# A graph layer over sorted edges: messages weighted before the product and formed without a transpose

## The chip, the cores and the metric

The kernel runs on one core of a Trainium2 chip. The metric is device time in microseconds, the median of several runs. Engines: PE is TensorE's matmuls and PEld its weight loads, DVE is VectorE, ACT is ScalarE, POOL is GpSimd, SP is SyncE.

## The reference

A message-passing layer over 12,500 nodes and 400,000 edges, sorted by `dst`. In the kernel the gather goes by `dst` and the sum by `src`.

```python
h = relu(layernorm(x)) @ W_in2f.T
Wij = (smu(f_ij @ W_f1.T + b_f1) @ W_f2.T + b_f2) * rcut_ij[:, None]
agg = segment_sum(h[idx_j] * Wij, idx_i)           # idx_j = dst, idx_i = src
out = x + smu(agg @ W_o1.T + b_o1) @ W_o2.T + b_o2
# smu(x) = ((1 + a) x + (1 - a) x erf(mu (1 - a) x)) / 2, a = 0.01, mu = 2.5
```

## The kernel before

The edges are cut into 784 units of 512 (four tiles of 128 edges; `TILES_U` is 4). The units run in ten rounds (`SIZES`). Within a round each edge's message, a row of 128 numbers and a key, is scattered to DRAM into the bucket of its source node (112 buckets). One round later the buckets are read back and summed by one-hot matmuls in TensorE, beside the next round's units. At the end (the last 110 us) the output layers run over all nodes.

Five engines each have their own program over the same steps ("beats"), written out by hand, and wait for each other by semaphores that count units. A step n works on several units at once; `has(k)` and `at(k)` mean the unit n-k:

- PE: first layer of unit n (`filter1`, L1198, into `p_z`), bucket sums (`bucket_sum`, L1252), transpose of unit n-2 (`turn`, L1209, `hg` into `p_m`), rank of unit n-1 among its buckets (`rank`, L1224 and L1240, into `p_pos`), the target rows h[dst] of unit n-1 (`targets`, L1218, one-hot times a window of h in three bf16 parts, into `p_h`), filter of unit n-1 (`filter2`, L1203, into `p_w`).
- ACT: gelu of unit n (L703), key and weighting of unit n-2 (L707, L719: `p_m` times edge weight into `msg`), copy of the target rows of unit n-1 (L713, `p_h` into `hg`), limits (L726, L727).
- DVE: one-hots for a bucket sum (L1025), the activation's second half (L975), one-hots for targets and buckets (L979, L984), places in the bucket of unit n-1 (`places`, L999, from `p_pos`), adding a bucket sum (L1038), row numbers (`row_numbers`, L1010), and last `product_of` of unit n-1 (L991: (`p_w` + bias) times `hg`, into `hg`).
- POOL: four scatters (L584) of unit n-2, each of 128 rows, once row numbers, key and message are there.
- SP issues the loads of attributes, `dst`, windows of h and buckets.

Before the change features lie on the partitions in `p_w`, `p_h` and `hg`, and edges on the partitions only after the transpose; the edge weight is a factor per edge and is applied after it. `msg` and `row_idx` have four slots (`RING`), `hg` two buffers. In the order of PE's program the transpose stands ahead of rank, targets and filter:

```python
if st.has(2):
    turn(st.at(2), st.v(2))
if st.has(1):
    rank(...); targets(...); filter2(...)
```

Of the kernel before, what the change touches and what calls it, by code (L numbers as in the profile page):

```python
# [84 lines left out]
def build(nc, n_nodes, n_edges, n_real, F, R, t):  # L85
# [47 lines left out]
    with ctx:  # L133
# [27 lines left out]
        bias_w = sb("bias_w", [F, 1])  # L161
# [48 lines left out]
        with ExitStack() as ahead_only:  # L210
# [17 lines left out]
        p_w = ps("p_w", [F, TILES_U, LANES])  # L228
        p_h = ps("p_h", [F, TILES_U, LANES])
        p_m = ps("p_m", [LANES, TILES_U, F])  # L230
        p_u = [p_w, p_h]
# [24 lines left out]
        s_cast = sem("s_cast")  # L256
        s_limit, s_last = sem("s_limit"), sem("s_last")
# [20 lines left out]
        s_z, s_gelu, s_smu, s_w, s_pick, s_ph, s_hg, s_prod, s_turn, s_msg, s_key = (  # L278
            sem(n) for n in ("s_z", "s_gelu", "s_smu", "s_w", "s_pick", "s_ph", "s_hg", "s_prod", "s_turn", "s_msg", "s_key"))
# [13 lines left out]
        N_LD = 5  # L293
# [102 lines left out]
        def beats(eng, step, tail=True):  # L396
# [7 lines left out]
            for c in range(SEG_LAG + n_groups + TAIL_MORE if tail else 2):  # L404
                step(Beat(rounds, None, c))
# [14 lines left out]
        def _(sp):  # L420
# [38 lines left out]
            sp.dma_start(bias_w[:, :], t["biases"][0, 0, :].unsqueeze(1)).then_inc(s_w_f2, 16)  # L459
# [5 lines left out]
            for dst, src in ((w_o1[:, :], t["w_o1T"]), (w_o2[:, :], t["w_o2T"]),  # L465
                             (bias_o1[:, :], t["biases"][0, 1, :].unsqueeze(1)),
                             (bias_o2[:, :], t["biases"][0, 2, :].partition_broadcast(NODE_P)),
                             (bias_f2[:, :], t["biases"][0, 0, :].partition_broadcast(LANES))):
# [82 lines left out]
        def _(pool):  # L551
# [36 lines left out]
            def step(st):  # L588
                if st.opens(2) and st.has(2):
                    if 0 < st.rnd_of(2) < BUFS:  # L590
                        pool.wait_ge(s_zero[st.rnd_of(2)], 16 * BUCKETS)
                    if st.rnd_of(2) >= BUFS:
                        pool.wait_ge(s_seg, first_item[st.rnd_of(2) - BUFS + 1])
                if st.i is None and st.rnd == 0 and st.c == mid_step:
                    pool.wait_ge(s_zero[0], 16 * BUCKETS)
                if st.has(2):
                    n = st.at(2)
                    scatter(n, st.ring(2), TILES_U if n.i is not None else max(0, min(TILES_U, real_tiles - n.base * TILES_U)))
# [29 lines left out]
        def _(act):  # L628
# [771 lines left out]
```

## Time and profile before

| | us |
|---|---|
| median of 3 runs | 5579.22 |
| lowest, highest | 5545.98, 5605.46 |
| the profiled execution | 5579.22 |
| its span in the profile | 5577.0 |

| engine | busy us | share of the span | instructions |
|---|---|---|---|
| PE | 4184.2 | 75% | 23774 |
| PEld | 2798.9 | 50% | 23774 |
| DVE | 3472.6 | 62% | 11848 |
| ACT | 2174.3 | 39% | 7302 |
| POOL | 3037.6 | 54% | 3173 |

The mean granted TensorE clock is 0.886 of full speed. A busy engine is one that works on an instruction; waits, branches and the issue of DMAs by SP and ACT aren't counted. The ends of matmuls are modelled in the profile. "remote" and "another core or an unknown queue" are the profile's words for a wait whose end it can't put down to an instruction; with one core there is no other core.

### The profile page before, as it was taken

Reading aid. Unit: us, or ns where it says so; the run is one execution under the profiler, and the core shown is the slowest. Engines: PE = TensorE matmul, PEld = TensorE weight load, DVE = VectorE, ACT = ScalarE, POOL = GpSimd, SP = SyncE. Lnnn points to the kernel's source line nnn. Section 1 sums busy time; section 2 is a strip of 40 time slices with the busy share of each in tenths; the row PEclk is TensorE's granted clock in tenths of the full one; section 3 lists DMA queues with packets and bytes.
Section 4 is the critical chain, followed back from the end, with each engine's and each line's share of the span. In section 5 each row is a group of like instructions: output and inputs, shape, how many; then the busy total and the mean of one; then the engine's idle time right before and its main releaser. Section 6 shows DMA issues by size and latency. Waiting matters only on the chain.

```text
span 5577.0 us, 97190 instructions
## 1 busy us (share of the span) xinstructions
PE 4184.2 (75%) x23774; PEld 2798.9 (50%) x23774; DVE 3472.6 (62%) x11848; ACT 2174.3 (39%) x7302; POOL 3037.6 (54%) x3173
## 2 busy tenths in 40 slices
PE   6666667777677777777777787787777887887788
PEld 3344334444454445444454455554555565555557
DVE  6555556565665556665656666666666666666667
ACT  4555434333333333333333333333333333333333
POOL 4545555555555555555555555555555555555553
PEclk8878879998988889988989999988888988988889
DMA  6444434444444334433434444444444455554446
GB/s 179 114 125 126 124 112 140 137 137 134 138 127 115 115 112 119 123 115 115 120 114 120 126 139 141 141 144 126 122 125 126 148 153 138 149 152 132 131 141 195
DMA packets 459545, 737.14 MB, mean 132 GB/s; under 512 B 87168, under 2 KB 255466, under 8 KB 459104
## 3 DMA queue, kind: packets, MB, share of 16 engines
q1 hardware_dynamic: 291606, 461.44, 30.7%
q0 software_dynamic: 100000, 206.60, 11.1%
q10 hardware_dynamic: 67626, 65.48, 3.6%
q8 instruction: 129, 2.11, 0.2%
q14 instruction: 184, 1.51, 0.1%
HBM read 465.36 MB, written 267.82 MB: 131 GB/s over the span
## 4 chain that ended last, share of the span: by engine, by line
another core or an unknown queue 32%; PE 26%; issue 16%; DVE 12%; ACT 10%; ACTq 2%; DMA 1%; DVEq 0%; SPq 0%
PE p_h L1218 5%; PE p_m L1209 5%; PE p_seg L1252 4%; ACT msg L719 4%; PE p_w L1203 4%; PE p_z L1198 4%; DVE hg L991 3%; DVE product L999 3%; ACT hg L713 2%; PE p_pos L1240 2%; DVE onehot L984 1%; PE p_pos L1224 1%; ACT place_max L726 1%; ACTq L682 1%
## 5 line engine op out<-in xcount | busy, mean ns | idle before, releaser
L584 POOL DMA_INDIRECT sorted_rows<-msg,row_idx x3125 | 2997.2, 959 | 2457.0 <-DVE row_idx L1010 1038.0
L999 DVE CUSTOM_DVE_ANT_0 product<-onehot,p_pos,start_at 128x112 bf16<-128x112 bf16 x3136 | 849.2, 326 | 973.2 <-remote 896.1
L719 ACT ACTIVATE msg<-p_m,weight 128x128 f32<-128x128 f32 x3136 | 893.3, 368 | 1401.9 <-remote 900.3
L1209 PE MATMUL p_m<-ident,hg 128*128 128x128 f32 x3136 | 578.8, 314 | 1073.0 <-DVE hg L991 845.3
L1252 PEld LDWEIGHTS p_seg<-seg_hot,seg 128*128 128x128 f32 x8288 | 1063.3, 195 | 431.4 <-issue 426.4
L1252 PE MATMUL p_seg<-seg_hot,seg 128*128 128x112 f32 x8288 | 1076.6, 278 | 87.6 <-issue 76.7
L1209 PEld LDWEIGHTS p_m<-ident,hg 128*128 128x128 f32 x3136 | 392.5, 158 | 1276.9 <-DVE hg L991 824.8
L1198 PE MATMUL p_z<-attr,w_f 128*128 128x512 f32 x1568 | 872.0, 639 | 147.7 <-issue 78.5
L991 DVE SCALAR_TENSOR_TENSOR hg<-p_w,bias_w,hg 128x512 f32<-128x512 f32 x784 | 587.9, 750 | 587.8 <-remote 285.3
L1203 PE MATMUL p_w<-act,w_f 128*128 128x512 f32 x1568 | 941.1, 685 | 10.6 <-issue 5.8
L703 ACT ACTIVATE gelu<-p_z 128x512 f32<-128x512 f32 x784 | 473.4, 604 | 1096.8 <-remote 692.8
L975 DVE SCALAR_TENSOR_TENSOR act<-p_z,gelu 128x512 f32<-128x512 f32 x784 | 538.3, 687 | 456.4 <-issue 290.3
L1218 PE MATMUL p_h<-pick,win 128*128 128x512 bf16 x2352 | 777.4, 446 | 14.9 <-issue 13.5
L713 ACT COPY hg<-p_h 128x512 f32<-128x512 f32 x784 | 464.9, 593 | 746.4 <-remote 537.8
L1198 PEld LDWEIGHTS p_z<-attr,w_f 128*128 128x128 f32 x1568 | 317.9, 212 | 634.0 <-issue 507.4
L1025 DVE SCALAR_TENSOR_TENSOR seg_hot<-seg,p_iota 128x560 f32<-128x560 f32 (+2 forms) x700 | 582.0, 837 | 11.9 <-DMA ends<-ends 6.4
L984 DVE TENSOR_TENSOR onehot<-p_iota,node_l 128x448 bf16<-128x448 f32 x784 | 482.2, 615 | 0.0
L1203 PEld LDWEIGHTS p_w<-act,w_f 128*128 128x128 f32 x1568 | 357.5, 228 | 176.3 <-issue 75.0
L1240 PE MATMUL p_pos<-onehot,before 128*128 128x112 bf16 x3136 | 326.0, 234 | 7.2 <-issue 7.2
L1224 PE MATMUL p_pos<-onehot,not_before 128*128 128x112 bf16 x3136 | 322.5, 233 | 1.5 <-issue 1.5
L1218 PEld LDWEIGHTS p_h<-pick,win 128*128 128x128 bf16 x2352 | 221.8, 111 | 145.5 <-issue 76.1
L979 DVE TENSOR_SCALAR pick<-ends,win_row 128x512 bf16<-128x512 uint16 x784 | 284.5, 363 | 0.0
(114 smaller groups left out, 2188.6 us busy)
## 6 DMA issues: line engine op xcount, KB each, us to landing
seg<-sorted_rows SPq DMA_DIRECT2D x448, 322.5 KB
seg<-sorted_rows SPq DMA_DIRECT2D x196, 516.0 KB
ends<-ends SPq DMA_DIRECT2D x392, 256.0 KB
sorted_rows<-msg,row_idx POOLq DMA_INDIRECT x3125
sorted_rows<-zero_rows ACTq DMA_DIRECT2D x336, 129.0 KB
win<-h SPq DMA_DIRECT2D x392, 96.0 KB
attr<-in_attrT SPq DMA_DIRECT2D x392, 80.0 KB
seg<-sorted_rows SPq DMA_DIRECT2D x56, 387.0 KB
```

Of the source, the lines that this page charges most:

```text
L584: pool.indirect_dma_start(out=sorted_rows[:, :], out_offset=bass.IndirectOffsetOnAxis(ap=row_idx[:, slot, k:k + 1], axis=0), in_=msg[:, sl ...
L713: act.copy(hg[:, v, :, :], p_h[:, :, :]).then_inc(s_hg, 1)
L719: last = act.activation(msg[:, slot, k, 0:F], p_m[:, k, :], ACT.Copy, scale=weight[:, bass.ds(n.value(TILES_U, k), 1)])
L975: dve.scalar_tensor_tensor(act1[:, v, :], p_z[:, :], SMU_L, gelu[:, v, :], ALU.mult, ALU.add).then_inc(s_smu, 1)
L991: dve.scalar_tensor_tensor(hg[:, v, :, :], p_w[:, :, :], bias_w[:, :], hg[:, v, :, :], ALU.add, ALU.mult).then_inc(s_prod, 1)
L999: last = dve.tensor_tensor_reduce(out=product[:, k, :], in0=onehot[:, slot, k, :], in1=p_pos[:, 0:BUCKETS], scale=1.0, scalar=start_at[:, ...
L1025: dve.scalar_tensor_tensor(seg_hot[:, it.slot, 0:n, :], seg[:, it.slot, 0:n, F:F + 1].to_broadcast([LANES, n, NODE_P]), -float(LANES * (it ...
L1198: pe.matmul(p_z[:, :], w_f1[:, :], attr[:, q, v * UNIT:(v + 1) * UNIT], start=True, stop=True).then_inc(s_z, 1)
L1203: pe.matmul(p_w[:, :, :].rearrange("f k e -> f (k e)"), w_f2[:, :], act1[:, v, :], start=True, stop=True).then_inc(s_w, 1)
L1209: last = pe.transpose(p_m[:, k, :], hg[:, v, k, :], ident[:, :])
L1218: last = pe.matmul(p_h[:, :, :].rearrange("f k e -> f (k e)"), win[:, q, part * F:(part + 1) * F], pick[:, v, :], start=(part == 0), stop= ...
L1252: last = pe.matmul(out, seg[:, it.slot, l * it.tiles + k, 0:F], seg_hot[:, it.slot, l * it.tiles + k, :], start=(k == 0), stop=(k == it.ti ...
```

## The change

Edges lie on the partitions from the start, so there is no transpose. The filter of a unit is eight f32 matmul instructions whose stationary operand is a 128-edge piece of `act1`, instead of two over all 512 edges, and the target rows are twelve bf16 matmuls with a piece of the one-hot stationary, instead of three. ScalarE no longer copies `p_h` plainly: it writes it times the edge weight into `hg`. The bias of the filter is copied by ScalarE into the PSUM bank first (two banks `p_w`, in turn), and the filter adds onto it; `bias_f2` is loaded as a row for that. VectorE multiplies `p_w` by `hg` straight into `msg`. Key and scatter belong to unit n-1 of a step instead of n-2. At the start eight small matmuls write to the two banks.

```diff
-            def take_targets(n, v):
+            def weigh(n, v):
                 wait_for(act, s_ph, n, 1, 1)
-                wait_for(act, s_turn, n, 1, -1)
-                act.copy(hg[:, v, :, :], p_h[:, :, :]).then_inc(s_hg, 1)
-
-            def weigh(n, slot):
-                wait_for(act, s_turn, n, 1, 1)
-                wait_for(act, s_scat[slot], n.over(RING), 16 * TILES_U)
+                wait_for(act, s_msg, n, 1, -1)
                 for k in range(TILES_U):
-                    last = act.activation(msg[:, slot, k, 0:F], p_m[:, k, :], ACT.Copy, scale=weight[:, bass.ds(n.value(TILES_U, k), 1)])
-                last.then_inc(s_msg, 1)
+                    last = act.activation(hg[:, v, k, :], p_h[:, k, :], ACT.Copy, scale=weight[:, bass.ds(n.value(TILES_U, k), 1)])
+                last.then_inc(s_hg, 1)
...
+            def add_to_bias(n, v):
+                if n.i is None and n.base == 0:
+                    act.wait_ge(s_bank, 1)
+                wait_for(act, s_msg, n, 1, -1)
+                act.copy(p_w[v][:, :, :], bias_f2[:, :].unsqueeze(1).to_broadcast([LANES, TILES_U, F])).then_inc(s_bias, 1)
...
                 if st.has(1):
-                    take_targets(st.at(1), st.v(1))
+                    weigh(st.at(1), st.v(1))
+                    keys(st.at(1), st.ring(1), st.rnd_of(1))
                 if st.has(0):
...
                     limits(st.at(), st.ring(), st.rnd)
+                    add_to_bias(st.at(), st.v())
...
-            def product_of(n, v):
+            def message(n, v, slot):
                 wait_for(dve, s_hg, n, 1, 1)
                 wait_for(dve, s_w, n, 1, 1)
-                dve.scalar_tensor_tensor(hg[:, v, :, :], p_w[:, :, :], bias_w[:, :], hg[:, v, :, :], ALU.add, ALU.mult
-                                         ).then_inc(s_prod, 1)
+                wait_for(dve, s_scat[slot], n.over(RING), 16 * TILES_U)
+                dve.tensor_tensor(msg[:, slot, :, 0:F], p_w[v][:, :, :], hg[:, v, :, :], ALU.mult).then_inc(s_msg, 1)
...
             def filter2(n, v):
                 wait_for(pe, s_smu, n, 1, 1)
-                wait_for(pe, s_prod, n)
-                pe.matmul(p_w[:, :, :].rearrange("f k e -> f (k e)"), w_f2[:, :], act1[:, v, :], start=True, stop=True).then_inc(s_w, 1)
-
-            def turn(n, v):
-                wait_for(pe, s_prod, n, 1, 1)
-                wait_for(pe, s_msg, n)
+                wait_for(pe, s_bias, n, 1, 1)
                 for k in range(TILES_U):
-                    last = pe.transpose(p_m[:, k, :], hg[:, v, k, :], ident[:, :])
-                last.then_inc(s_turn, 1)
+                    last = pe.matmul(p_w[v][:, k, :], act1[:, v, k * LANES:(k + 1) * LANES], w_f2[:, :],
+                                     start=False, stop=(k == TILES_U - 1), skip_group_check=True)
+                last.then_inc(s_w, 1)
...
                 wait_for(pe, s_pick, n, 1, 1)
                 wait_for(pe, s_hg, n)
-                for part in range(PARTS):
-                    last = pe.matmul(p_h[:, :, :].rearrange("f k e -> f (k e)"), win[:, q, part * F:(part + 1) * F], pick[:, v, :],
-                                     start=(part == 0), stop=(part == PARTS - 1))
+                for k in range(TILES_U):
+                    for part in range(PARTS):
+                        last = pe.matmul(p_h[:, k, :], pick[:, v, k * LANES:(k + 1) * LANES], win[:, q, part * F:(part + 1) * F],
+                                         start=(part == 0), stop=(part == PARTS - 1))
                 last.then_inc(s_ph, 1)
...
                 for it in st.items(1):
                     bucket_sum(it)
-                if st.has(2):
-                    turn(st.at(2), st.v(2))
```

In POOL's `step` every 2 becomes a 1 (`scatter(st.at(1), ...)`).

## Rows read from the trace of the kernel before

**Rows 1.** By stage: window; us; busy us (instructions) of PE, PEld, DVE, ACT, POOL; clock; DMA share; GB/s.

```profile
60.00:790.00 730.00, 495.80 (x2273) 279.15 (x2271) 412.55 (x1580) 346.77 (x1105) 403.09 (x420) 0.81 0.45 122
790.00:1570.00 780.00, 552.16 (x3163) 361.51 (x3163) 468.61 (x1639) 302.47 (x1017) 430.05 (x450) 0.93 0.46 135
...
3136.00:5465.00 2329.00, 1855.66 (x10979) 1285.65 (x10978) 1517.92 (x5057) 878.65 (x3040) 1290.35 (x1345) 0.89 0.47 137
```

**Rows 2.** Waits of POOL: engine, line waited for, releaser: us in total, times, longest.

```profile
POOL sorted_rows L584 <- DVE row_idx L1010: 1038.0, 286, 6.3
POOL sorted_rows L584 <- issue: 928.6, 2709, 27.8
POOL sorted_rows L584 <- ACT msg L719: 486.7, 129, 7.6
...
POOL sorted_rows L584 <- ACT msg L707: 3.7, 1, 3.7
```

**Rows 3.** Timeline, one cycle: start, us, engine, line, operation, out<-in, count [idle before <-releaser].

```profile
3015.97 0.95 POOL L584 DMA_INDIRECT sorted_rows<-msg,row_idx  x1 [3.89 <-DVE row_idx L1010]
...
3016.38 0.66 PE L1209 MATMUL p_m<-ident,hg 128*128 128x128 f32 x4 [1.23 <-DVE hg L991]
...
3017.17 1.14 ACT L719 ACTIVATE msg<-p_m,weight 128x128 f32<-128x128 f32 x4 [0.76 <-issue]
...
3017.27 0.81 PE L1218 MATMUL p_h<-pick,win 128*128 128x512 bf16 x3
...
3017.91 1.02 PE L1203 MATMUL p_w<-act,w_f 128*128 128x512 f32 x2
...
3018.71 0.33 DVE L999 CUSTOM_DVE_ANT_0 product<-onehot,p_pos,start_at 128x112 bf16<-128x112 bf16 x1 [0.34 <-PE p_pos L1240]
...
3019.63 1.26 PE L1252 MATMUL p_seg<-seg_hot,seg 128*128 128x112 f32 x10
...
3020.18 0.58 ACT L713 COPY hg<-p_h 128x512 f32<-128x512 f32 x1 [1.87 <-remote]
...
3021.70 0.75 DVE L991 SCALAR_TENSOR_TENSOR hg<-p_w,bias_w,hg 128x512 f32<-128x512 f32 x1 [1.52 <-remote]
...
3023.20 0.36 PE L1240 MATMUL p_pos<-onehot,before 128*128 128x112 bf16 x4
...
3024.46 0.60 ACT L703 ACTIVATE gelu<-p_z 128x512 f32<-128x512 f32 x1 [3.41 <-remote]
3024.80 0.95 POOL L584 DMA_INDIRECT sorted_rows<-msg,row_idx  x1 [0.30 <-issue]
...
3027.53 0.33 DVE L999 CUSTOM_DVE_ANT_0 product<-onehot,p_pos,start_at 128x112 bf16<-128x112 bf16 x1 [0.95 <-remote]
3027.54 1.14 ACT L719 ACTIVATE msg<-p_m,weight 128x128 f32<-128x128 f32 x4 [2.38 <-remote]
...
3028.66 0.17 DVE L1010 TENSOR_TENSOR row_idx<-place,place_max 128x4 int32<-128x4 f32 x1
...
3029.18 0.75 DVE L991 SCALAR_TENSOR_TENSOR hg<-p_w,bias_w,hg 128x512 f32<-128x512 f32 x1 [0.36 <-ACT hg L713]
...
3029.58 0.95 POOL L584 DMA_INDIRECT sorted_rows<-msg,row_idx  x1 [3.82 <-DVE row_idx L1010]
```

**Rows 4.** Timeline, the cycle before that one: POOL's first scatter and the release.

```profile
3002.29 0.95 POOL L584 DMA_INDIRECT sorted_rows<-msg,row_idx  x1 [3.87 <-DVE row_idx L1010]
...
3013.92 0.33 DVE L999 CUSTOM_DVE_ANT_0 product<-onehot,p_pos,start_at 128x112 bf16<-128x112 bf16 x1 [0.26 <-remote]
3013.93 1.14 ACT L719 ACTIVATE msg<-p_m,weight 128x128 f32<-128x128 f32 x4 [1.68 <-remote]
```

**Rows 5.** Groups of instructions: line, operation, shapes, count | busy us, mean ns | idle before.

```profile
L1252 PE MATMUL p_seg<-seg_hot,seg 128*128 128x112 f32 x8288 | 1076.6, 278 | 87.6 <-issue 76.7 <-DVE agg L1038 9.4
...
L1240 PE MATMUL p_pos<-onehot,before 128*128 128x112 bf16 x3136 | 326.0, 234 | 7.2 <-issue 7.2
...
L1133 DVE TENSOR_TENSOR x_out<-p_pos,x_out 112x512 f32<-112x512 f32 x14 | 9.5, 680 | 0.7 <-PE p_pos L1271 0.7
```

More of the change, by code:

```diff
@@ L227, in build @@
         p_z = ps("p_z", [LANES, BANK])
[L228 to L231, printed above, removed]
+        p_w = [ps(f"p_w{v}", [LANES, TILES_U, F]) for v in range(2)]
+        p_h = ps("p_h", [LANES, TILES_U, F])
         p_pos = ps("p_pos", [LANES, BANK])
@@ L403, in beats @@
                             step(Beat(rnd, i, c))
-            for c in range(SEG_LAG + n_groups + TAIL_MORE if tail else 2):
+            for c in range(SEG_LAG + n_groups + TAIL_MORE if tail else 1):
                 step(Beat(rounds, None, c))
@@ L588, in step @@
             def step(st):
[L589 to L593, printed above, removed]
+                if st.opens(1) and st.has(1):
+                    if 0 < st.rnd_of(1) < BUFS:
+                        pool.wait_ge(s_zero[st.rnd_of(1)], 16 * BUCKETS)
+                    if st.rnd_of(1) >= BUFS:
+                        pool.wait_ge(s_seg, first_item[st.rnd_of(1) - BUFS + 1])
                 if st.i is None and st.rnd == 0 and st.c == mid_step:
                     pool.wait_ge(s_zero[0], 16 * BUCKETS)
-                if st.has(2):
-                    n = st.at(2)
-                    scatter(n, st.ring(2), TILES_U if n.i is not None else max(0, min(TILES_U, real_tiles - n.base * TILES_U)))
+                if st.has(1):
+                    n = st.at(1)
+                    scatter(n, st.ring(1), TILES_U if n.i is not None else max(0, min(TILES_U, real_tiles - n.base * TILES_U)))
             def add_bias(g, turn):
@@ L1054, in step @@
                     row_numbers(st.at(1), st.v(1), st.ring(1))
-                    product_of(st.at(1), st.v(1))
+                    message(st.at(1), st.v(1), st.ring(1))
                     smu(st.at(), st.v())
@@ L1074, in step @@
                     row_numbers(st.at(1), st.v(1), st.ring(1))
-                    product_of(st.at(1), st.v(1))
+                    message(st.at(1), st.v(1), st.ring(1))
                 if st.rnd == 0 and st.i is None and st.c == 2:
@@ L1186, in first_layer @@
                 last.then_inc(s_hm, 1)
+            for v in range(2):
+                for k in range(TILES_U):
+                    last = pe.matmul(p_w[v][:, k, :], ident_bf[:, :], ident_bf[:, :], start=(k == 0), stop=(k == TILES_U - 1))
+            last.then_inc(s_bank, 1)
             transpose_nodes(0)
@@ L1216, in targets @@
                 wait_for(pe, s_hg, n)
[L1217 to L1219 removed]
+                for k in range(TILES_U):
+                    for part in range(PARTS):
+                        last = pe.matmul(p_h[:, k, :], pick[:, v, k * LANES:(k + 1) * LANES], win[:, q, part * F:(part + 1) * F],
+                                         start=(part == 0), stop=(part == PARTS - 1))
                 last.then_inc(s_ph, 1)
@@ L1329, in everywhere @@
                     for k in range(TILES_U):
-                        pe.matmul(p_m[:, k, :], ident[:, :], bias_f2[:, :], start=(k == 0), stop=False)
+                        pe.matmul(p_w[0][:, k, :], ident[:, :], bias_f2[:, :], start=(k == 0), stop=False)
                     for k in range(TILES_U):
-                        last = pe.matmul(p_m[:, k, :], act1[:, 0, k * LANES:(k + 1) * LANES], w_f2[:, :],
+                        last = pe.matmul(p_w[0][:, k, :], act1[:, 0, k * LANES:(k + 1) * LANES], w_f2[:, :],
                                          start=False, stop=(k == TILES_U - 1))
```

34 lines of the change are left out of this document (16 added, 18 removed).

## The prediction

> **What bounds the kernel now.** I read four views: the busy times of the engines by stage, the waits of POOL, the timeline of one full cycle with a second one as a check, and the groups of instructions. The stages [rows 1] say that no engine's busy time sets the pace. Four scatters are one unit, so 420, 450 and 1345 scatters in 730, 780 and 2329 us are 6.95, 6.93 and 6.93 us per unit. The first stage has no bucket sums and the others have them; TensorE's granted clock is 0.81 in the first and 0.93 in the second; the pace is the same. Per unit of the last stage PE is busy 5.5 us, VectorE 4.5, ScalarE 2.6. The one thing that is alike everywhere is POOL's scatters, so I follow them.
>
> POOL's waits [rows 2] account for the main part of the span: 2709 short pauses of 0.34 us between scatters (928.6 us), and 416 restarts after a real wait (286 + 129 + 1), which cost 1038.0 + 486.7 + 3.7 = 1528 us, 3.67 us each. With the scatters' own 3125 x 0.96 us that is 5450 us. About 781 units in 416 runs means some 365 runs of eight scatters (two units) and some 51 of four. The page names row_idx as the releaser of most; in the timeline it ends 0.15 us after the message, so both are near.
>
> The timeline [rows 3] shows one such run of eight. POOL starts at 3015.97, issues its last scatter at 3024.80 and starts again at 3029.58: a cycle of 13.61 us. The reader is to see what happens to TensorE's results meanwhile. The second rank (L1240) is issued at 3023.20 and drawn as ended at 3023.56, but VectorE, which waits for it, starts at 3027.53; ScalarE starts L719 in the same instant, on the transpose. In the check [rows 4] both came at 3013.93, 11.6 us after POOL's start at 3002.29, and here too it is 11.6 us. So **TensorE's results reach the others late while POOL's scatters are being worked off**. Inside the run they arrive one by one: transpose +1.2 us after POOL's start (L719 at 3017.17), rank +2.7, target rows +4.2, filter +5.7 (L991), first layer +8.5 (L703), and everything else together at +11.6, about 1.4 us per scatter. The Trainium skill (Perfetto Trace Analysis, Tensor Engine Instruction) says that a matmul's end is an estimate in the profile and that the propagation of its semaphore isn't shown; the trace agrees, since the 4.0 us from 3023.56 to 3027.53 stand in no TensorE row.
>
> POOL's restart is then a chain: release at 3027.54, weighting in ScalarE 1.14, and 0.90 until the scatter's start at 3029.58. The wait is long because the message of unit n needs **seven** arrivals counted from POOL's start: transpose (of the unit before), rank, targets, filter of unit n, then the first layer and bucket sum of a later one, and only then the transpose of unit n.
>
> **The change, part by part.**
> - *turn goes.* The transpose is 0.66 us of PE per unit [rows 3], and one of six arrivals per step goes with it. In PE's order it also stood ahead of rank, targets and filter and waited for the product; nothing in PE now waits for VectorE's product of the unit before.
> - *Targets and filter in pieces.* Twelve bf16 matmuls of 128 columns instead of three of 512, and eight f32 ones instead of two. Four L1240 pieces of 112 columns take 0.36 us together against 0.234 for one [rows 3, 5]: about 0.05 apart, so twelve of 128 columns take 0.7 to 0.8 us, against 0.81 now. Ten L1252 pieces take 1.26 with 0.278 for one: 0.11 apart, so eight take 1.1 to 1.2 against 1.02. The other bound, with no overlap, is 12 x 0.234 + 8 x 0.278 = 5.0 us instead of 1.8. The rows of the same form lie at the low end, so I take PE at -0.6 us per unit, which is worth nothing by itself: PE waits anyway.
> - *ScalarE.* The copy (0.58) goes and the bias copy into PSUM comes, same size the other way; taken at 0.6, bounds 0.3 (half, as nothing shows a PSUM write of this size) and 1.2. The weighting, 1.14, moves from the end of the chain to between targets and product. The bias copy is last in its step and waits for a message two units back, long done; behind it stands only the next step's gelu. The p_h bank is freed by 1.14 instead of 0.58, of no consequence at 6.9 us per unit.
> - *VectorE.* The product (0.75) becomes a tensor_tensor, 0.68 by L1133 [rows 5]. It takes over the wait for the scatter slot, four units back; row_numbers just ahead of it waited for that already. Bound: 0 to -0.1.
> - *Lag.* Scatter of unit n-1 instead of n-2: the last step is saved, 7 us. Start-up gains eight small matmuls, under 1 us, beside the first loads.
>
> **The sum.** What counts is the arrival on which POOL restarts. After the change, from POOL's start with unit c, PE's order is first layer, bucket sum, rank, targets, filter; so the filter of unit c+2 is the **fifth** arrival. (That of c+1 is produced before or just at POOL's start, and its message comes a VectorE step of 4.5 us after that of c, less the 0.75 that POOL takes to start: 4 us in, before the first four scatters are out at 5.05.) Three cases:
> - A: it takes the fifth place, +8.5 us. Product 0.7 and start 0.75 to 0.9 end before the eight scatters are worked off at 11.6, so the cycle is about 11.5 us, 2.1 less than 13.6.
> - B: the first place (+1.2) is too early for the first layer to use, and the filter comes with the release. 11.6 + 0.7 + 0.75 = 13.0, a saving of 0.6.
> - C: the targets come with the release too. 11.6 + 1.14 + 0.7 + 0.75 = 14.2, a loss of 0.6.
>
> I take A for 0.45 of the cycles, B for 0.4, C for 0.15: 0.95 + 0.24 - 0.09 = 1.1 us, times 365 cycles = 400 us. Runs of four scatters I leave as they are. 5579 - 400 is **5180 us**. The profiled execution is the median run (5579.22; span 5577.0), the runs spread over 5546 to 5605, so about 1% is what a measurement of this kernel can tell from no change.
>
> **The rivals.**
> 1. *Every cycle is A, or runs grow beyond eight.* The floor is how fast scatters are worked off: 11.6 / 8 = 1.45 us, 5.8 per unit, 784 x 5.8 + 130 for start and end = 4680 us. For it: VectorE's 4.5 us would allow it. Against: a longer run has no release in it. Chance 0.10 for under 4780.
> 2. *The whole chain falls into the gap (slower).* If rank, targets and filter all arrive with the release, VectorE's places come before the product: from 3027.53 to the end of row_idx at 3028.83, product start 3029.18, end about 3029.9, scatter 3030.7 instead of 3029.58 [rows 3]. That is +1.1 x 416 = +460 us, 6040 us. The old order hid this chain behind the older unit's transpose; the new one has no older unit in stock. It decides once fewer than about three arrivals pass in a run; in the two cycles read four or five did. If half the cycles go so and half like B, nothing changes. Chance 0.12 for a clear loss, 0.08 for no change.
> 3. *Small matmuls make TensorE the bound.* Without overlap the pieces add 3.2 us and the transpose takes 0.7 away: 5.5 + 2.5 = 8.0 us per unit, 6400 us. With half the overlap missing it is 6.4 us per unit and still below today's 6.9, where the rival begins to decide. The Trainium skill (Perfetto Trace Analysis, Matmuls) calls larger matmuls more efficient than smaller ones, and by its page TensorE: Matmul & The Clock Gate (Back-to-back issue gap), 81 ns against 131 ns in a stream, the targets would cost an estimated 12 x 0.081 - 3 x 0.131 = 0.6 us more per unit. The rows speak against the case: L1240's own pieces run 0.05 apart. Chance 0.04.
> 4. *The change does nothing*, as POOL is held by something else, a landing or a bucket load. Then time stays at 5570. Against it: the release falls 11.6 us after the start in both cycles, and its readers are readers of TensorE. Chance 0.03.
>
> **How the numbers follow.** The forecast, a mix of A and B with some C, has 0.63; its own range is 4780 (nearly all A) to 5500 (B with C). Rival 1 gives 0.10, rival 2 0.20, rival 3 0.04, rival 4 0.03. Faster by over 1% (under 5523): 0.63 + 0.10 = 0.73. Within 1%: 0.08 + 0.03 = 0.11. Slower: 0.12 + 0.04 = 0.16. The range reaches from 4780 to 5640 and leaves out rival 1's lower part and the clear losses, about 2 in 10.
>
> **What would show it.** In the new trace: POOL's restarts cost 2.2 to 3.0 us each instead of 3.67, with about as many or somewhat fewer; the last wait before a restart is the product's for the filter; the release still comes 11.6 us after the start of a run of eight; PE's busy time per unit falls slightly. If most restarts follow places and weighting that begin in the same instant, rival 2 is right. If the pieces stand 0.1 us or more apart for targets, rival 3. The prediction fails if the number of arrivals within a run isn't what limits, for instance if runs of four become the rule: each such run pays a release and a restart for one unit, 5.8 + 0.7 + 0.8 = 7.3 us per unit, more than now.

## The result and the profile after

| | before | after |
|---|---|---|
| median us | 5578.68 | 5767.89 |
| lowest, highest | 5545.98, 5605.46 | 5755.56, 5774.13 |
| span of the profiled execution | 5577.0 | 5749.3 |

The ratio is 1.034, 95% interval 1.030 to 1.038: the kernel became 3.4% slower where 7% faster was forecast, and the time lies outside the range.

The busy times of the engines on the page of the kernel after:

```profile
PE 4327.1 (75%) x32406; PEld 3547.2 (62%) x32406; DVE 3410.0 (59%) x11848; ACT 2118.5 (37%) x7302; POOL 3038.4 (53%) x3173
```

TensorE has 8,632 instructions more (784 units times 9 for targets, 6 for the filter and 4 fewer for the transpose is 8,624, and eight at the start), for only 143 us more of busy time. The same three stages as in [rows 1], with the same columns:

```profile
60.00:790.00 730.00, 467.08 (x3396) 368.04 (x3395) 400.21 (x1572) 340.52 (x1101) 395.63 (x412) 0.76 0.44 122
790.00:1570.00 780.00, 585.38 (x4214) 475.64 (x4213) 442.40 (x1569) 276.34 (x973) 413.66 (x433) 0.79 0.46 129
3136.00:5465.00 2329.00, 1809.65 (x14188) 1501.04 (x14188) 1427.88 (x4888) 832.16 (x2945) 1253.82 (x1306) 0.88 0.46 133
```

The scatters in these windows are 412, 433 and 1306 where they were 420, 450 and 1345. The last gives 7.13 us per unit instead of 6.93. The loss is spread over the whole run, and the clock isn't its cause. The mean granted clock did fall, from 0.886 to 0.83, and in the second stage from 0.93 to 0.79, but in the last stage it is 0.88 for 0.89 and 2.9% fewer scatters fit all the same. Two versions below also run at a lower clock than their counterpart and are faster: `a1_one_part` (0.805) than the kernel after, `b6_whole` (0.865) than the kernel before (0.87 to 0.88 beside it).

The largest waits after, and all those of POOL's scatters (engine, line waited for, releaser: us, times, longest):

```profile
ACT hg L711 <- remote: 2804.8, 378, 12.0
POOL sorted_rows L581 <- DVE msg L992: 1739.1, 482, 5.7
DVE product L999 <- remote: 1356.7, 306, 8.8
POOL sorted_rows L581 <- issue: 881.4, 2641, 22.4
DVE msg L992 <- ACT hg L711: 448.8, 146, 6.6
...
POOL sorted_rows L581 <- PE p_seg L1253: 7.0, 2, 4.6
```

Against [rows 2] there are 484 restarts of 3.61 us instead of 416 of 3.67: 1746 us instead of 1528, +218. The short pauses fell by 47. The sum, +171, accounts for the difference of the spans, 172. So the restarts carry the loss. Counted over the whole trace, with a run of scatters ending where POOL idles for over 1 us, it is the runs of eight that got longer: 315 with a mean cycle of 13.80 us before, 323 with 14.32 after. Runs of four are about as many (70 and 76) and as long (7.30 and 7.34 us). The releaser is now the message, and behind it stands ScalarE's weighting, which waited 2805 us for the target rows.

One cycle of the timeline, to be held against [rows 3]:

```profile
3009.46 0.96 POOL L581 DMA_INDIRECT sorted_rows<-msg,row_idx  x1 [2.67 <-DVE msg L992]
...
3010.94 1.26 PE L1253 MATMUL p_seg<-seg_hot,seg 128*128 128x112 f32 x10
...
3012.24 0.36 PE L1241 MATMUL p_pos<-onehot,before 128*128 128x112 bf16 x4
...
3012.43 0.83 PE L1219 MATMUL p_h<-win,pick 128*128 128x128 bf16 x12
...
3013.10 1.11 PE L1208 MATMUL p_w<-w_f,act 128*128 128x128 f32 x8
...
3014.95 1.14 PE L1253 MATMUL p_seg<-seg_hot,seg 128*128 128x112 f32 x7
...
3016.54 0.35 PE L1253 MATMUL p_seg<-seg_hot,seg 128*128 128x112 f32 x1 [0.45 <-issue]
...
3017.95 0.38 PE L1253 MATMUL p_seg<-seg_hot,seg 128*128 128x112 f32 x2 [1.06 <-issue]
...
3017.98 0.33 DVE L999 CUSTOM_DVE_ANT_0 product<-onehot,p_pos,start_at 128x112 bf16<-128x112 bf16 x1 [3.16 <-remote]
...
3018.30 0.96 POOL L581 DMA_INDIRECT sorted_rows<-msg,row_idx  x1 [0.30 <-issue]
...
3021.03 1.14 ACT L711 ACTIVATE hg<-p_h,weight 128x128 f32<-128x128 f32 x4 [9.29 <-remote]
...
3022.20 0.69 DVE L992 TENSOR_TENSOR msg<-p_w,hg 128x512 f32<-128x512 f32 x1 [2.84 <-ACT hg L711]
...
3023.80 0.96 POOL L581 DMA_INDIRECT sorted_rows<-msg,row_idx  x1 [4.54 <-DVE msg L992]
```

TensorE issued the targets at 3012.43; they are drawn as ended at 3013.26. ScalarE, which had been idle for 9.29 us, sees them at 3021.03. That is 11.57 us after POOL's start at 3009.46 and 2.7 us after the last scatter was issued. Then come the weighting, 1.14, the product, 0.69, and POOL starts at 3023.80: a cycle of 14.34 us. The rank, issued just before the targets, was still seen inside the run (3017.98). The instant 3021.03, at which everything held becomes visible together, is called the release. Behind 3014.95, TensorE itself issues in small lots with gaps of 0.45 to 1.06 us that no other engine explains; that its queue backs up is a reading of these gaps.

### The profile page after: what moved, and what is told of

It reads as the page before. It is cut to its first block and busy times, and to the rows that moved or that the text cites. A ratio compares the mean times of both kernels' runs of the same rounds, so it can differ in the third digit from the quotient of the medians.

```text
span 5749.3 us, 112809 instructions
## 1 busy us (share of the span) xinstructions
PE 4327.1 (75%) x32406; PEld 3547.2 (62%) x32406; DVE 3410.0 (59%) x11848; ACT 2118.5 (37%) x7302; POOL 3038.4 (53%) x3173
## 5 line engine op out<-in xcount | busy, mean ns | idle before, releaser
L711 ACT ACTIVATE hg<-p_h,weight 128x128 f32<-128x128 f32 x3136 | 894.7, 370 | 3102.5 <-remote 2804.8
L1253 PE MATMUL p_seg<-seg_hot,seg 128*128 128x112 f32 x8288 | 1275.6, 298 | 337.3 <-issue 318.7
L1208 PE MATMUL p_w<-w_f,act 128*128 128x128 f32 x6272 | 1144.1, 327 | 223.2 <-issue 215.2
L1208 PEld LDWEIGHTS p_w<-w_f,act 128*128 128x128 f32 x6272 | 983.2, 233 | 240.2 <-issue 237.9
L1219 PE MATMUL p_h<-win,pick 128*128 128x128 bf16 x9408 | 826.9, 250 | 293.3 <-ACT hg L711 210.9
L992 DVE TENSOR_TENSOR msg<-p_w,hg 128x512 f32<-128x512 f32 x784 | 539.0, 688 | 736.0 <-ACT hg L711 448.8
L1219 PEld LDWEIGHTS p_h<-win,pick 128*128 128x128 bf16 x9408 | 700.7, 114 | 326.1 <-issue 319.8
L1225 PEld LDWEIGHTS p_pos<-onehot,not_before 128*128 128x128 bf16 x3136 | 254.3, 110 | 450.6 <-issue 438.5
L725 ACT COPY p_w<-bias_f 128x512 f32<-128x512 f32 x784 | 477.9, 610 | 0.0
L1241 PEld LDWEIGHTS p_pos<-onehot,before 128*128 128x128 bf16 x3136 | 232.2, 111 | 64.3 <-issue 64.1
```

The source lines that it names most:

```text
L711: last = act.activation(hg[:, v, k, :], p_h[:, k, :], ACT.Copy, scale=weight[:, bass.ds(n.value(TILES_U, k), 1)])
L992: dve.tensor_tensor(msg[:, slot, :, 0:F], p_w[v][:, :, :], hg[:, v, :, :], ALU.mult).then_inc(s_msg, 1)
L1208: last = pe.matmul(p_w[v][:, k, :], act1[:, v, k * LANES:(k + 1) * LANES], w_f2[:, :], start=False, stop=(k == TILES_U - 1), skip_group_ch ...
L1219: last = pe.matmul(p_h[:, k, :], pick[:, v, k * LANES:(k + 1) * LANES], win[:, q, part * F:(part + 1) * F], start=(part == 0), stop=(part ...
L1225: last = pe.matmul(p_pos[:, 0:BUCKETS], not_before[:, :], onehot[:, slot, k, :], start=False, stop=False, skip_group_check=True)
L1241: last = pe.matmul(p_pos[:, 0:BUCKETS], before[:, :], onehot[:, slot, k, :], start=False, stop=False, skip_group_check=True)
```

## The experiments

Every version was timed beside the kernel before. Before took 5567 to 5579 us in some sessions (the expectations say calls) and 5710 to 5733 in others, so only ratios are set side by side. **Theory M**: while scatters are worked off, the other engines get to see TensorE's finished matmuls only slowly, by their number, not by results (A, the prediction) nor by TensorE's work or the instant of issue (T).

**Pieces alone, and fewer of them.** `b1_pieces` puts only the pieces into the kernel before:

```diff
-                pe.matmul(p_w[:, :, :]..., w_f2[:, :], act1[:, v, :], start=True, stop=True).then_inc(s_w, 1)
+                for k in range(TILES_U):
+                    last = pe.matmul(p_w[:, k, :], w_f2[:, :], act1[:, v, k * LANES:(k + 1) * LANES], start=True, stop=True)
+                last.then_inc(s_w, 1)
...
+                for k in range(TILES_U):
+                    for part in range(PARTS):
+                        last = pe.matmul(p_h[:, k, :], win[:, q, part * F:(part + 1) * F], pick[:, v, k * LANES:(k + 1) * LANES], ...)
```

> The kernel before with its order, layout and transpose, but the target rows cut into twelve matmuls of 128 columns instead of three of 512 and the filter into four f32 matmuls (eight instructions) instead of one (two). Same results. Theory M: transpose 4, rank 8, targets 12 is 24 matmuls, so targets or filter come with the end of the run, and the chain filter, product, transpose, weighting falls into the gap: 5.2 to 5.8 us of gap instead of 3.8, 5900 to 6300 us. Rivals A and T: the results have the same number and nearly the same issue times, 5560 to 5640.

Measured: 6175.90 us, ratio 1.109 (1.107 to 1.111), the largest loss of all. Its page:

```profile
PE 4359.6 (71%) x35534; PEld 3776.7 (61%) x35534; DVE 3465.5 (56%) x11848; ACT 2204.1 (36%) x7302; POOL 3035.2 (49%) x3173
```

The same sums are computed and nothing else changed. TensorE's busy time grew by 175 us and the time by 609.

`a1_one_part` takes from the kernel after two of the three bf16 parts of the targets (it leaves out the lower parts of h):

```diff
-                    for part in range(PARTS):
-                        last = pe.matmul(p_h[:, k, :], pick[...], win[:, q, part * F:(part + 1) * F], ...)
+                    last = pe.matmul(p_h[:, k, :], pick[:, v, k * LANES:(k + 1) * LANES], win[:, q, 0:F], start=True, stop=True)
```

> The changed kernel with the first of the three bf16 parts of the target rows alone: four matmuls per unit for the targets instead of twelve (the two lower parts of h are left out). Theory M: while a run of eight scatters is worked off only about 20 TensorE matmuls become visible (17 was the middle before, 19 after), whatever results they belong to. From the start of a run the targets are then the 24th matmul instead of the 32nd and come late in the run or with its end in about half the runs; the weighting leaves the gap there and the time falls to 5450 to 5650. Rival A (as predicted: a number of results): the targets are the fourth result as before, nothing changes, 5720 to 5790. Rival T (what is issued later than some 5 us after POOL's start waits for the end): the targets are issued 0.5 us earlier at most, nothing changes either, 5720 to 5790.

Measured: 5618.87 us, 1.010 (1.009 to 1.012). 2.3 of the 3.4% are gone with 8 of the 12 target matmuls of a unit, 6,272 in all. The two ratios are from different sessions, which shifts them by up to about 1% (below).

**Matmuls of no size.** `b3_tiny`:

```diff
+                for k in range(8):
+                    pe.matmul(p_pos[:, 200 + k:201 + k], before[:, :], before[:, 0:1], start=False, stop=False, skip_group_check=True)
```

> The kernel before, with eight matmuls of one column each added per unit to the rank's bank (columns that nobody reads); nothing waits for them by name. Theory M (while eight scatters are worked off, only some 20 of TensorE's matmuls become visible to the other engines, whatever their size): the rank and all behind it come eight matmuls later, more cycles get only part of their results ahead of the release, so a clear loss, about 5700 to 6000 us. Theory A (so many results, as predicted) and a theory by TensorE's work: the matmuls are about 0.2 to 0.4 us of TensorE's time and no new result, so 5560 to 5610 us.

Measured: 5881.61 us, 1.057 (1.050 to 1.063). They add no result and nobody reads them. The new matmuls' own row, and POOL's waits:

```profile
L1240 PE MATMUL p_pos<-before 128*128 128x1 bf16 x6272 | 284.2, 166 | 18.2 <-issue 18.2
```

```profile
POOL sorted_rows L584 <- ACT msg L719: 1232.1, 310, 8.3
...
POOL sorted_rows L584 <- DVE row_idx L1010: 503.8, 150, 5.7
```

Restarts (these two rows): 460 for 1736 us, against 415 for 1525 in [rows 2]. The number of results is refuted as the measure. This run alone leaves TensorE's work open, as the new matmuls are busy for 284 us and the loss is 305; `b1_pieces` lost 609 for 175.

**The cause is the scatter by a list.** `b2_plain_stores` and `a2_plain_stores` replace POOL's scatters, in the kernels before and after, by stores of the same bytes to rows in order, from ScalarE's queue. `b5_software_stores` leaves them with POOL:

```diff
-                    pool.indirect_dma_start(out=sorted_rows[:, :],
-                                            out_offset=bass.IndirectOffsetOnAxis(ap=row_idx[:, slot, k:k + 1], axis=0),
-                                            in_=msg[:, slot, k, :], in_offset=None).then_inc(s_scat[slot], 16)
+                    at = rnd % BUFS * buf_rows - starts[rnd] * SPACE + (k * LANES if k < 3 else CAP)
+                    pool.dma_start(sorted_rows[bass.ds(n.value(SPACE, at), LANES), :], msg[:, slot, k, :]).then_inc(s_scat[slot], 16)
```

None of the three puts a message into its bucket.

> The kernel before, where POOL scatters nothing: ScalarE's queue stores the same 128 rows of 516 bytes four times per unit with plain hardware DMAs, to rows in order and not to the buckets (so which edge goes to which bucket is left out; all other work and all waits remain). If POOL's scatters are what holds TensorE's results back: results visible 0.1 to 0.2 us after their matmuls, pace set by VectorE's 4.5 us per unit and waits, 3700 to 4400 us. If it is the DMA traffic or something in TensorE itself: 5300 to 5700.

> The same for the changed kernel: plain hardware DMAs from ScalarE's queue to rows in order instead of POOL's scatters (the buckets are left out). If POOL's scatters are the cause, 3700 to 4300 us, and the changed kernel is then not slower than the kernel before with the same edit, rather 0 to 5% faster as VectorE and TensorE have less to do. If not, 5400 to 5800.

> The kernel before, with each scatter by a list of rows replaced by a plain store of the same 128 rows of 516 bytes to rows in order, still issued by POOL on its own queue. It leaves out which bucket a message goes to, so the sums are of the wrong rows. If the hold on TensorE's results comes from the indirect form (the list of rows read by POOL): 3900 to 4300 us, as with stores from ScalarE's queue (3979). If it comes from POOL writing descriptors for any transfer of its queue: 5200 to 5700 us.

Measured: 3978.81, 3887.82 and 3755.3 us. The page of the last:

```profile
PE 3568.6 (95%) x23774; PEld 2517.2 (67%) x23774; DVE 3421.9 (91%) x11848; ACT 2175.3 (58%) x7302; POOL 1717.3 (46%) x3173
```

Without the list of rows TensorE is busy 95% of the span in the last and 91% in the two others. With ScalarE's stores it is the new order that is 2.3% faster (3888 to 3979, one run each). The stores from POOL's own queue, issued by the same engine with the same bytes, hold nobody. Nor is it what is moved: POOL's queue carried the same packets and bytes in both forms (kind: packets, MB, share), first before, then `b5_software_stores`:

```profile
q0 software_dynamic: 100000, 206.60, 11.1%
q0 software_dynamic: 100000, 206.60, 17.3%
```

So the new order gains a little where nothing is scattered by a list, and loses 3.4% where it is.

**Order inside the step.** `a3_sums_last` moves the bucket sums of the kernel after behind the filter. `b4_turn_first` puts the transpose of the kernel before ahead of the bucket sums.

```diff
+                    filter2(st.at(1), st.v(1))
+                for it in st.items(1):
+                    bucket_sum(it)
...
+                if st.has(2):
+                    turn(st.at(2), st.v(2))
                 for it in st.items(1):
                     bucket_sum(it)
```

> The kernel after, with the bucket sums put last in TensorE's step, behind rank, targets and filter. Theory M: in a run of eight scatters the order is first layer 2, rank 8, targets 12 (22 matmuls), filter 8 (30), then the ten or so of the bucket sum; the targets now come late within the run instead of with the release, the filter with the release. The gap falls from 4.5 to about 3.0 to 3.4 us, so about 5350 to 5550 us. Theory A (results counted): targets third, filter fourth of a run, both ahead of the release by 3 us or more, and the gap falls to about 1.6 us, so 4800 to 5100 us. If the order inside the step does not matter: 5740 to 5790 us.

> The kernel before, with the transpose of unit n-2 put ahead of the bucket sums in TensorE's step, behind the first layer. Theory M: between the start of a run and the transpose that POOL's restart hangs on there were some 33 matmuls, and now some 23; in part of the cycles it comes within the run, and the weighting is done when the eight scatters are worked off. 5150 to 5450 us. Theory A (results counted): the transpose is the sixth arrival instead of the seventh, about +10 us instead of +11.6, the weighting ends about with the release, the gap falls by 1 to 1.5 us: 5000 to 5250 us. If it comes with the release all the same: 5540 to 5600 us.

Measured: 5712.83 (1.024, 1.020 to 1.029) and 6023.68 (1.078, 1.073 to 1.083). Both miss what theory M had said. The first gained 0.9%, not 4 to 7, which is no more than ratios shift between sessions. The targets are then matmul 22 of a run, and in 81% of the runs of eight the weighting still starts 11 us or more after POOL's start, against 96% in the kernel after. The second shows what my count left out, a wait inside TensorE's own program:

```profile
PEld p_m L1209 <- DVE hg L991: 1627.3, 460, 12.4
ACT hg L713 <- remote: 1502.5, 232, 10.4
PE p_m L1209 <- DVE hg L991: 1464.8, 326, 11.6
```

The transpose waits for the product, 1465 us on PE instead of 845 before, and bucket sums, rank and targets stand behind it. The bucket sums had covered that wait.

**The cost by itself.** `m1_alone` and `m2_counts` have no part of the layer: POOL issues stores, TensorE starts matmuls in the same instant, ScalarE makes one small copy when it sees a signal.

```diff
+            for k in range(S):                                   # POOL
+                pool.indirect_dma_start(out=rows[:, :], out_offset=bass.IndirectOffsetOnAxis(ap=idx[:, k:k + 1], axis=0), in_=msg[:, k, :], in_offset=None).then_inc(s_sc, 16)
...
+            for k in range(60):                                  # TensorE
+                last = pe.matmul(p_a[:, 0:1], left[:, :], right[:, 0:1], start=True, stop=True)
+            last.then_inc(s_m, 1)
```

> No part of the computation: a kernel that measures the disputed cost by itself, in eight phases, three times over. In each phase TensorE runs 48 matmuls in a row, ScalarE does one small copy for every one that it sees finished, and POOL, in six of the phases, issues 16 stores of 128 rows of 516 bytes meanwhile. Phases: (1) matmuls of 1 column, no stores; (2) the same with scatters by a list of rows; (3) 512 columns bf16, no stores; (4) the same with scatters; (5) 1 column with scatters, only the last matmul signals; (6) f32 matmuls of 128 columns with scatters; (7) 512 columns bf16 with plain stores from POOL's queue; (8) copies by VectorE instead of matmuls, with scatters. Theory M (a limit on matmuls, some 2.5 of them per scatter of 1.4 us, whatever their size): phases 2, 4 and 5 take about as long as each other, about 18 to 25 us, and 1 and 3 take under 5 and about 12 us; phase 6 sends twice as many instructions (f32 goes twice) and takes longest; phase 7 is like 3; phase 8 is not held. If it is the signals that are slow, phase 5 is as quick as phase 1 and 6 is like 2. If it is TensorE's work, phase 2 is quick.

The phase of 48 one-column matmuls, each with a signal, under 16 scatters (timeline):

```profile
156.99 1.73 PE L349 MATMUL p_a<-right,left 128*128 128x1 bf16 x48 [2.33 <-ACTq L225]
157.21 0.96 POOL L145 DMA_INDIRECT rows<-msg,idx  x1 [5.77 <-ACTq L225]
157.93 2.40 ACT L228 ACTIVATE seen<-one 128x1 f32<-128x1 f32 x22
...
165.81 0.30 ACT L228 ACTIVATE seen<-one 128x1 f32<-128x1 f32 x2 [1.13 <-remote]
167.23 0.39 ACT L228 ACTIVATE seen<-one 128x1 f32<-128x1 f32 x3 [1.12 <-remote]
...
176.13 0.95 POOL L145 DMA_INDIRECT rows<-msg,idx  x1 [0.30 <-issue]
...
179.26 0.20 ACT L228 ACTIVATE seen<-one 128x1 f32<-128x1 f32 x1 [1.91 <-remote]
179.97 0.39 ACT L228 ACTIVATE seen<-one 128x1 f32<-128x1 f32 x3 [0.50 <-remote]
```

TensorE is done at 158.72. ScalarE answers 22 signals without a hole, then one to three every 0.7 to 2.1 us, and the last at 180. Without scatters the phase takes 4.9 us (5.9 in the first round). ScalarE runs 48 copies here, so this phase alone doesn't tell a held signal from a held copy; a single signal does. With 512 columns it is 12 to 13 without stores, 10.35 in all three rounds under plain stores by POOL, and 22.8, 11.3 and 22.9 under scatters; the f32 phase took 25 to 30. It varies: in the first of the three rounds the quoted phase was over after 10 us. One signal for all 48 came after 7, 24 and 3 us. The 48 copies by VectorE were through after 3.9 us in each round, nearly without a hold. So `m2_counts` asks by number:

> No part of the computation: the disputed cost by itself once more. In each phase POOL issues 8 scatters of 128 rows and TensorE starts N matmuls in the same instant, of which only the last signals; ScalarE does one small copy when it sees the signal. N is 5, 10, 15, 20, 25, 30, 40 and 60 with one column, then 10, 20 and 30 with 512 columns. Then a phase in which TensorE and ScalarE take turns twenty times (matmul, copy, matmul), and one of 140 copies by VectorE, each with a signal that ScalarE answers. Three times over. Theory M: up to a number between 15 and 30 the signal comes 1 to 3 us after the start, above it the signal comes later and later, and above 40 only with the release, 11.5 us after the first scatter, with the same numbers for 1 and for 512 columns (their own 0.2 us each set apart). VectorE's 140 signals all come in 14 us without a hole. If the hold goes by TensorE's time, 512 columns are held at smaller N; if by signals, no N is held. Taking turns costs about 1 us a turn while in credit and more behind it.

Its timeline, third round: 20, 25, 30, 40 and 60 matmuls of one column, eight scatters and one signal each; POOL's first scatter and ScalarE's answer are shown. The last rows are the phase with VectorE:

```profile
357.91 0.96 POOL L214 DMA_INDIRECT rows<-msg,idx  x1 [1.63 <-ACTq L391]
358.52 0.20 ACT L394 ACTIVATE seen<-one 128x1 f32<-128x1 f32 x1 [14.12 <-PE p_a L573]
...
369.37 0.96 POOL L217 DMA_INDIRECT rows<-msg,idx  x1 [1.67 <-ACTq L396]
370.83 0.20 ACT L399 ACTIVATE seen<-one 128x1 f32<-128x1 f32 x1 [12.10 <-PE p_a L577]
...
380.80 0.96 POOL L220 DMA_INDIRECT rows<-msg,idx  x1 [1.63 <-ACTq L401]
382.93 0.20 ACT L404 ACTIVATE seen<-one 128x1 f32<-128x1 f32 x1 [11.90 <-DMA rows<-msg,idx]
...
392.23 0.95 POOL L223 DMA_INDIRECT rows<-msg,idx  x1 [1.63 <-issue]
399.60 0.20 ACT L409 ACTIVATE seen<-one 128x1 f32<-128x1 f32 x1 [16.47 <-remote]
...
403.65 0.95 POOL L226 DMA_INDIRECT rows<-msg,idx  x1 [1.64 <-issue]
...
406.79 0.26 PE L589 MATMUL p_a<-right,left 128*128 128x1 bf16 x4 [1.15 <-issue]
...
415.54 0.20 ACT L414 ACTIVATE seen<-one 128x1 f32<-128x1 f32 x1 [15.74 <-remote]
...
461.29 2.21 DVE L454 COPY mark<-one 128x1 f32<-128x1 f32 x35 [142.91 <-issue]
...
470.89 0.15 DVE L454 COPY mark<-one 128x1 f32<-128x1 f32 x1 [0.51 <-issue]
...
473.02 4.69 DVE L454 COPY mark<-one 128x1 f32<-128x1 f32 x76 [0.45 <-issue]
```

From POOL's first scatter to the answer, in the three rounds:

| matmuls | 10 | 20 | 25 | 30 | 40 | 60 |
|---|---|---|---|---|---|---|
| us | 0.2, 0.2, 0.2 | 0.6, 0.6, 0.6 | 2.1, 1.4, 1.5 | 3.0, 3.0, 2.1 | 4.3, 7.5, 7.4 | 11.5, 12.0, 11.9 |

The hold goes by the number of matmuls, with a single signal: some 20 pass at once, and 60 come with the release that this study has seen all along. Two things did not go as expected. Thirty matmuls of 512 columns were answered after 8.2 to 9.1 us, at their own end, and twenty turns of matmul and copy went at 0.48 us each without a hole; but the 48 of 512 columns in `m1_alone`, 0.21 us apart, were held in two rounds of three. So it matters too how fast they come, and where that line runs was not measured. And VectorE is held as well. It runs 35 of its 140 copies in 2.21 us, then one to five at a time, and the last 76 without a hole from 473.02 on, 11.5 us after that phase's first scatter at 461.54.

Theory M as a rule for TensorE alone was too narrow. VectorE's instructions are held too once there are many; in this kernel TensorE has the most (23,774 before, against 11,848 on VectorE).

**Fewer matmuls.** `b6_whole` lets VectorE add up the four one-hot tiles, so that the rank takes 2 matmuls instead of 8; `b7_halves` stops after the first addition, at 4; `a4_whole` is the same as the first in the kernel after, and `a5_whole_sums_last` puts its bucket sums last too.

```diff
+            def add_tiles(n, slot):
+                wait_for(dve, s_hot, n, 1, 1)
+                dve.tensor_tensor(halves[:, slot, :, :], onehot[:, slot, 0:2, :], onehot[:, slot, 2:4, :], ALU.add).then_inc(s_half, 1)
+                wait_for(dve, s_half, n, 1, 1)
+                dve.tensor_tensor(whole[:, slot, :, :], halves[:, slot, 0:1, :], halves[:, slot, 1:2, :], ALU.add).then_inc(s_whole, 1)
...
-                for k in range(TILES_U):
-                    last = pe.matmul(p_pos[:, 0:BUCKETS], before[:, :], onehot[:, slot, k, :], ...)
+                for k in range(1):
+                    last = pe.matmul(p_pos[:, 0:BUCKETS], before[:, :], whole[:, slot, k, :], ...)
```

> The kernel before, with the four one-hot tiles of a unit added up by VectorE (two small additions, estimated 0.45 us per unit), so that the rank takes 2 matmuls per unit instead of 8. Theory M: six matmuls fewer per unit, the reverse of the eight added in the last run (+305 us): 5250 to 5450 us. By results or by TensorE's busy time (0.7 us less per unit, but it waits anyway): 5560 to 5620 us, VectorE's longer step making it rather slower.

> The kernel before, with the one-hot tiles added in pairs (one small addition by VectorE, estimated 0.3 us), so that the rank takes 4 matmuls instead of 8. Theory M: two thirds of the gain of the version with 2, about 5350 to 5480 us. By results: 5560 to 5600 us.

> The kernel after, with the same edit (rank by 2 matmuls per unit instead of 8). Theory M: targets are matmul 26 of a run instead of 32, filter 34 instead of 40; part of the cycles get the targets ahead of the release: 5450 to 5650 us. By results: 5750 to 5800 us.

> The kernel after, with rank by 2 matmuls per unit and the bucket sums last in TensorE's step. Theory M: the targets are matmul 16 of a run and the filter 24, so that about half the cycles get the targets before the release: 2 to 4% faster than the kernel after with rank by 2 matmuls alone (1.0065 of before), so 0.97 to 0.985 of before. If a3's small gain is all that the order gives (1%): 0.995 to 1.0.

Measured:

| | us | ratio to before | 95% interval |
|---|---|---|---|
| `b6_whole` | 5541.81 | 0.969 | 0.967 to 0.971 |
| `b7_halves` | 5573.20 | 0.975 | 0.972 to 0.977 |
| `a4_whole` | 5757.93 | 1.007 | 1.004 to 1.009 |
| `a5_whole_sums_last` | 5686.88 | 0.996 | 0.994 to 0.998 |

Before took 5715 and 5710 us in these sessions. Taken as ratios to 5579, theory M's ranges hold for the first three (0.941 to 0.977, 0.959 to 0.982, 0.977 to 1.013). `b6_whole` is the fastest of all versions that compute the layer, 3.1% under before, with VectorE's step 0.5 us longer (its additions take 278 and 218 ns). The order gave 1.0%, again across sessions: `a5_whole_sums_last` brings the targets to place 16 of a run, and I had expected 2 to 4%.

**Do ratios carry over from one session to another?** After and `b3_tiny` once more, unchanged:

> The kernel after, unchanged, once more, since the kernel before took 5579 us in the first calls and 5715 us in those with the rank by 2 matmuls. If the chip shifts both alike, the ratio to before is again 1.03 to 1.04; if it does not, the ratios of the two calls cannot be set side by side.

> The kernel before with eight matmuls of one column more per unit, unchanged, once more, for the same reason: 1.05 to 1.06 of before if ratios carry over.

Measured: 1.024 (1.021 to 1.026) and 1.065 (1.062 to 1.067), with before at 5733. They shift by about 1% of the time, in either direction, so differences of that size between sessions say nothing. That holds for the 0.9 and 1.0% by which the order of the bucket sums seemed to help. The signs against before in the same session stand.

## Why the prediction was wrong

**What bounds the kernel** was read rightly: POOL's scatters and restarts, with the release 11.6 us after the start of a run of eight (11.57 after the change), and TensorE's results late meanwhile. `b2_plain_stores` and `b5_software_stores` show the first, `m1_alone` the second.

**The step that failed is the sum's unit**: "What counts is the arrival on which POOL restarts", the filter as the fifth. Arrivals were the wrong thing to number. In [rows 3] results came about 1.4 us apart, which looked like one result per scatter. Counted in matmuls they were 4, 12, 15, 17 and 19, and the bucket sum's ten made it 29, with the release: a hold after some 20. After the change the run has first layer 2, bucket sum 10, rank 8, and the twelve of the targets are matmuls 21 to 32. They come with the release, and so does the filter. That is case C, given 0.15 of the cycles. In the trace of the kernel after it is the rule: in 309 of the 323 runs of eight the weighting before the restart began 11 us or more after POOL's start.

**C's price was right**: a cycle of 14.2 us was forecast, 14.34 is read, and 14.32 is the mean of all runs of eight. With C for all of its 365 cycles the prediction's own sum gives 5579 + 0.6 x 365 = 5798 us, near the 5768 measured. (The 365 was itself too high: the trace before has 315 runs of eight, 70 of four and 21 of eleven or twelve.) Its arithmetic also explains why the restart is no cheaper: before, ScalarE's weighting started at the release; now weighting and product both follow it, 0.69 more, and the transpose that went had cost nothing behind the release.

**Targets and filter in pieces** took 0.83 and 1.11 us, for 0.7 to 0.8 and 1.1 to 1.2 forecast. The error is the clause behind that, "worth nothing by itself: PE waits anyway". TensorE's time is free there, its number of instructions is not. What one costs, from pairs of ratios:

| pair | matmul instructions | time | per 1000 |
|---|---|---|---|
| before, `b3_tiny` | +6,272 | +5.7% | 0.90% |
| before, `b1_pieces` | +11,760 | +10.9% | 0.93% |
| before, `b8_tiny_again` | +6,272 | +6.5% | 1.03% |
| before, `b7_halves` | -3,136 | -2.5% | 0.81% |
| before, `b6_whole` | -4,704 | -3.1% | 0.66% |
| after, `a1_one_part` | -6,272 | -2.3% | 0.37% |
| `a0_again`, `a4_whole` | -4,704 | -1.7% | 0.37% |

The first five pairs are each from one session. The last two are not: with the other of the two ratios of the kernel after (1.024 and 1.034) in each, they give 0.2 and 0.6%.

In the old order the pieces alone cost 10.9% (`b1_pieces`), three times what the whole change lost. How much the rest of the change (no transpose, a shorter chain) gave back is not shown, as no run has the new order with whole matmuls: 1.034 / 1.109 makes it 6.8%, but at the new order's own price per matmul the pieces cost some 2 to 7% there, and the rest is worth anything from a loss of 1% to a gain of 3%. Whether the gain that was forecast existed stays open; without the scatter by a list it was 2.3%.

**The rivals.** Rival 1 (under 4780) did not happen; its floor of 1.45 us per scatter holds only while something is scattered by a list. Rival 2 had the right sign and place, at a milder point: targets and filter came with the release, the rank still inside the run, so no places stood in the gap. "It decides once fewer than about three arrivals pass" was near: three passed (first layer, bucket sum, rank). Rival 3 expected small matmuls to fill TensorE; it is busy 75% of the span in both kernels. Rival 4, that the change does nothing, is out by the measured 1.034. **The small terms** held: bias copy 0.61 for 0.6, product 0.69 for 0.68. **What would show it** said that restarts would cost 2.2 to 3.0 us each and TensorE's busy time would fall slightly; they cost 3.61, and it rose by 143 us.

## What to carry to other kernels

While GpSimd scatters by a list of rows, count instructions, not results or busy time: cutting matmuls into pieces that take hardly longer together cost 10.9% here. Look in the timeline for readers that start long after a matmul's drawn end, several in one instant; then prefer few wide matmuls, even if another engine has to add something up first (`b6_whole`, -3.1%). Work that nobody waits for may stand ahead of a matmul that waits for another engine: in `b4_turn_first` the bucket sums no longer did, and 7.8% were lost. Where a list isn't needed, plain stores from the same engine held nobody.

## What the runs showed of the hardware

- The release comes when the scatters are worked off, not when they are issued: eight take 11.6 us from the first start (1.45 us each, issued every 1.26), and sixteen 22.8 (`m1_alone`: first start 157.21, last signals 179.97), 1.42 each. The Trainium skill (Perfetto Trace Analysis, DMA Instruction — SWDGE (GPSIMD)) says that the profile ends such an instruction when its descriptors are written, not when the data has moved; the trace of `m2_counts` agrees. The eighth scatter of the phase with 20 matmuls ends at 367.70, and the next phase, which waits until all eight have landed, starts its first at 369.37, 11.46 us after 357.91.
- The same 128 rows of 516 bytes take POOL 0.96 us by a list and 0.54 as a plain store (`b5_software_stores`), and only the first form holds others.
- VectorE is held by the same scatters: 35, 41 and 35 of its 140 copies went without a hole in the three rounds of `m2_counts` (in 2.2 to 2.8 us).
- The list form holds others whatever rows the list names: in `m1_alone` and `m2_counts` it names rows in order.
- Not settled: which resource the scatter by a list and the many short instructions share; whether their number counts per engine or over all engines; whether it is the matmul or the weight load before it that counts, as every page here has about one load per matmul; and why the same phase of `m1_alone` ran with hardly any hold in one round of three. That a matmul costs less in the new order (0.2 to 0.6% per thousand against 0.7 to 1.0) was measured and not explained.
- Not ruled out: the recording itself. Every time in this document comes with a span and a granted clock from the profiler, which records each instruction, and the hold goes by the number of instructions. No run shows whether it is as strong without the profiler.
